# Graph attention and a mixture of experts: the heads written out, and one row factor in place of two

**Profiler page.** The page is one execution under the profiler, slowest core; times in us unless marked ns, Lnnn a source line. Parts: engine busy times, 40 slices in busy tenths (PEclk is TensorE's granted clock), DMA queues, the critical chain, the costliest instruction groups (busy, mean ns, idle before and its releaser), DMA issues.

```text
span 1215.6 us, 37881 instructions
## 1 busy us (share of the span) xinstructions
PE 1061.2 (87%) x15842; PEld 852.8 (70%) x15842; DVE 967.8 (80%) x1631; ACT 792.6 (65%) x700; POOL 139.3 (11%) x126
## 2 busy tenths in 40 slices
PE   2996799898989897979679608999999999999996
PEld 1664799898989897979546407667757766775772
DVE  6996699989898989897599826778778877877860
ACT  4783899989788897968277505456555645655540
POOL 4000000000000000000145160202210220221010
PEclk9998889989999898989889658999999999999998
DMA  6763511010011111120263355766766676676720
GB/s 209 256 236 101 193 38 73 38 38 38 38 38 38 38 38 38 38 81 4 88 200 121 113 199 181 262 220 242 251 230 243 240 260 219 241 251 230 243 79 17
DMA packets 54391, 173.36 MB, mean 143 GB/s; under 512 B 6624, under 2 KB 6624, under 8 KB 44512
## 3 DMA queue, kind: packets, MB, share of 16 engines
q1 hardware_dynamic: 46304, 143.93, 34.4%
q0 software_dynamic: 7952, 27.36, 6.5%
HBM read 151.09 MB, written 20.09 MB: 141 GB/s over the span
## 4 chain that ended last, share of the span: by engine, by line
PE 64%; DVE 17%; issue 7%; ACT 3%; DMA 3%; POOL 2%; DVEq 1%; SPq 0%; ACTq 0%; POOLq 0%
PE psum L1273 19%; PE psum L1284 19%; PE psum L1172 7%; PE psum L1186 7%; PE psum L1173 5%; PE psum L1236 3%; DVE gm L895 3%; ACT gm L649 3%; DVE gm L884 2%; POOL sorted_x L549 2%; DVE gm L891 2%; DVE a_sb L863 1%; DMA adj_in<-in_adj_dram 1%; PE psum L1242 1%; DMA s1row<-s_dram 1%
## 5 line engine op out<-in xcount | busy, mean ns | idle before, releaser
L649 ACT ACTIVATE gm<-s1row,bias_now 128x2048 uint8<-128x2048 f32 x208 | 395.5, 1988 | 60.1 <-PE psum L1173 47.4
L1172 PE MATMUL psum<-bda,gm 128*128 128x99 bf16 x4096 | 316.7, 209 | 7.5 <-DVE gm L895 5.2
L1172 PEld LDWEIGHTS psum<-bda,gm 128*128 128x128 fp8e4 x4096 | 313.8, 98 | 8.8 <-DVE gm L895 5.9
L925 DVE SCALAR_TENSOR_TENSOR w_lo<-stage,w_hi 128x2048 f16<-128x2048 f32 x88 | 201.5, 2291 | 88.3 <-ACT w_hi L663 88.3
L663 ACT ACTIVATE w_hi<-stage 128x2048 f16<-128x2048 f32 x88 | 167.7, 1905 | 114.1 <-DMA stage<-in_L_ffn_w_dram 114.1
L1273 PE MATMUL psum<-xgT,w_hi 128*128 128x256 f16 x1408 | 232.9, 274 | 0.8 <-ACT xgT L715 0.8
L1173 PE MATMUL psum<-bdn,gm 128*128 128x66 f16 x2816 | 232.3, 194 | 0.0
L1173 PEld LDWEIGHTS psum<-bdn,gm 128*128 128x128 fp8e4 x2816 | 218.0, 98 | 0.0
L1284 PE MATMUL psum<-w_hi,hidT 128*128 128x512 f16 x704 | 212.8, 379 | 0.0
L1273 PE MATMUL psum<-xgT,w_lo 128*128 128x256 f16 x704 | 192.7, 274 | 0.0
L1273 PEld LDWEIGHTS psum<-xgT,w_hi 128*128 128x128 f16 x1408 | 138.2, 98 | 19.8 <-ACT xgT L715 1.1
(11 more groups left out here) (190 smaller groups left out, 1373.4 us busy)
## 6 DMA issues: line engine op xcount, KB each, us to landing
stage<-in_L_ffn_w_dram SPq DMA_DIRECT2D x88, 1024.0 KB, 5.1
adj_in<-in_adj_dram SPq DMA_DIRECT2D x16, 1024.0 KB, 5.0
s1row<-s_dram SPq DMA_DIRECT2D x16, 1024.0 KB, 5.5
sorted_x<-zeros POOLq DMA_DIRECT2D x1, 5654.0 KB, 25.4
xg<-sorted_x POOLq DMA_DIRECT2D x11, 514.0 KB, 5.5
x_in<-in_x_dram SPq DMA_DIRECT2D x16, 256.0 KB, 2.6
px<-in_x_dram SPq DMA_DIRECT2D x16, 256.0 KB, 2.8
x_dram<-x SPq DMA_DIRECT2D x16, 256.0 KB, 2.1
```

The costliest lines, as they stand in the source:

```text
L649: act.activation(gm[j][:, :], s1row[hh][:, :], ACT.Relu, bias=bias_now[hh][:, j:j + 1], scale=STEEP).then_inc(step_ready, 1)
L925: dve.scalar_tensor_tensor(lo, stage[c % 2][:, :], SCALE, hi, ALU.mult, ALU.subtract).then_inc(w_lo_done, 1)
L1172: pe.matmul(sums[:, it, 0:WB], gm[j][:, it * P:(it + 1) * P].bitcast(fp8), src_a[:, j, :], start=False, stop=(j == NT - 1), skip_group_che ...
```

**Starting point.**

| | before |
|---|---|
| median of 3 runs | 1218.31 us (1215.58 to 1219.66) |
| the profiled execution | 1217.22 us, span 1215.6 us |
| TensorE busy | 1061.2 us (87%) |
| VectorE busy | 967.8 us (80%) |
| ScalarE busy | 792.6 us (65%) |
| the chain that ended last | PE 64%, DVE 17%, issue 7%, ACT 3%, DMA 3% |

**Computes.**

```python
seq = (x @ W_seq).reshape(N, H, DH)
score1 = jnp.einsum('nhd,d->hn', seq, a1)
score2 = jnp.einsum('nhd,d->hn', seq, a2)
scores = score1[:, :, None] + score2[:, None, :]
scores = jax.nn.leaky_relu(scores, negative_slope=ALPHA)
scores = scores + (1.0 - adj)[None, :, :] * MASK_VAL
attn = jax.nn.softmax(scores, axis=-1)
hidden = jnp.einsum('hij,jhd->ihd', attn, seq).reshape(N, D_IN)
```

**Change tried.** Loops and their dynamic indices are gone from the sixteen heads, on SyncE, ScalarE, VectorE and TensorE. ScalarE reads its bias in place and no longer copies it out for each head. The adjacency bytes hold -1 in fp8 (184) and the step bytes are signed and hold 127, so the AND gives +1 (56), and the XOR gives -1 or -0: the second sum comes out with its sign turned. The negated copy `bdn` is gone, and the sums are scaled by one row factor, the negative ratio of the two, where each had its own.

```diff
-    ONE_FP8 = 56.0
+    fp8, u8, i8 = mybir.dt.float8e4, mybir.dt.uint8, mybir.dt.int8
+    MINUS_ONE_FP8 = 184.0
+    SEVEN_BITS = 127.0
+    RATIO_CAP = 60.0
-    BD_STEPS = 9
+    BD_STEPS = 8
...
-        gm = [sb(f"gm{j}", [P, N], u8) for j in range(NT)]
+        gm = [sb(f"gm{j}", [P, N], i8) for j in range(NT)]
...
 # ScalarE
-            def head(h, hh, p):
-                act.activation(bias_now[hh][:, :], steep_bias[:, :, ds(h, 1)].rearrange("p t a -> p (t a)"), ACT.Copy).then_inc(bias_done, 1)
-                act.wait_ge(bias_done, h + 1)
-                act.wait_ge(s1_loaded[hh], 16 * (p + 1))
+            for h in range(H):
+                act.wait_ge(s1_loaded[h % 2], 16 * (h // 2 + 1))
                 for j in range(NT):
                     if j in ON_DVE:
                         continue
-                    if not isinstance(h, int) or h > 0:
-                        act.wait_ge(g_used, NT * (h - 1) + j + 1)
-                    act.activation(gm[j][:, :], s1row[hh][:, :], ACT.Relu, bias=bias_now[hh][:, j:j + 1], scale=STEEP).then_inc(step_ready, 1)
-
-            head(0, 0, 0)
-            head(1, 1, 0)
-            with act.Fori(1, PAIRS) as p:
-                head(2 * p, 0, p)
-                head(2 * p + 1, 1, p)
+                    at_least(act, g_used, NT * (h - 1) + j + 1)
+                    act.activation(gm[j][:, :], s1row[h % 2][:, :], ACT.Relu, bias=steep_bias[:, j, h:h + 1], scale=STEEP).then_inc(step_ready, 1)
...
 # VectorE
-            dve.tensor_scalar(sa[:, :, :], sx[:, :, :], 1.0 - ALPHA, 0.0, ALU.mult, ALU.min).then_inc(factors, 1)
-            dve.tensor_scalar(sc[:, :, :], sx[:, :, :], ALPHA - 1.0, 0.0, ALU.mult, ALU.min).then_inc(factors, 1)
+            dve.tensor_scalar(sr[:, :, :], sx[:, :, :], ALPHA - 1.0, RATIO_CAP, ALU.mult, ALU.min).then_inc(factors, 1)
...
-                elif k == 7:
-                    dve.wait_ge(bd_chain, done + 6)
-                    dve.tensor_scalar(bdn[b][:, :, :, :], bdt[b][:, :, :, :], -1.0, None, ALU.mult).then_inc(bd_chain, 1)
...
-                    dve.wait_ge(comb, (GROUPS + 2) * h + GROUPS)
-                    dve.tensor_tensor(a_sb[:, :, :], a_sb[:, :, :], fac_a[:, :, ds(h, 1)].to_broadcast([P, NT, C]), ALU.mult).then_inc(comb, 1)
                     dve.wait_ge(group_read, GROUPS * (h + 1))
-                    dve.tensor_tensor(c_sb[:, :, :], c_sb[:, :, :], fac_c[:, :, ds(h, 1)].to_broadcast([P, NT, C]), ALU.mult).then_inc(comb, 1)
+                    dve.tensor_tensor(c_sb[:, :, :], c_sb[:, :, :], fac_r[:, :, h:h + 1].to_broadcast([P, NT, C]), ALU.mult).then_inc(comb, 1)
...
-                        dve.tensor_scalar(gm[j][:, :], s1row[hh][:, :], neg_s2[:, j, ds(h, 1)], ONE_FP8, ALU.is_gt, ALU.mult).then_inc(on_dve, 1)
+                        dve.tensor_scalar(gm[j][:, :], s1row[hh][:, :], neg_s2[:, j, h:h + 1], SEVEN_BITS, ALU.is_gt, ALU.mult).then_inc(on_dve, 1)
...
-            head(0, 0, 0, True, False)
-            head(1, 1, 0, False, False)
-            with dve.Fori(1, PAIRS - 1) as p:
-                head(2 * p, 0, p, False, False)
-                head(2 * p + 1, 1, p, False, False)
-            head(H - 2, 0, PAIRS - 1, False, False)
-            head(H - 1, 1, PAIRS - 1, False, True)
+            for h in range(H):
+                head(h, h == 0, h == H - 1)
...
 # TensorE
-                small, of_small = (others[j], src_t) if j in COMPLEMENT else (gm[j], src_n)
+                small = others[j] if j in COMPLEMENT else gm[j]
...
-            head(0, 0, True)
-            head(1, 1, False)
-            with pe.Fori(1, PAIRS) as p:
-                head(2 * p, 0, False)
-                head(2 * p + 1, 1, False)
+            for h in range(H):
+                head(h, h % 2, h == 0)
```

More of the change, by code:

```diff
@@ L22, in gat_moe_kernel @@
     fp32, fp16, bf16, i32 = mybir.dt.float32, mybir.dt.float16, mybir.dt.bfloat16, mybir.dt.int32
-    fp8, u8 = mybir.dt.float8e4, mybir.dt.uint8
-    ONE_FP8 = 56.0
+    fp8, u8, i8 = mybir.dt.float8e4, mybir.dt.uint8, mybir.dt.int8
+    MINUS_ONE_FP8 = 184.0
+    SEVEN_BITS = 127.0
     ALU = mybir.AluOpType
@@ L82, in sb @@
         def sb(name, shape, dt, offset=None):
-            size = {fp32: 4, i32: 4, fp16: 2, bf16: 2, u8: 1}[dt]
+            size = {fp32: 4, i32: 4, fp16: 2, bf16: 2, u8: 1, i8: 1}[dt]
             for n in shape[1:]:
@@ L117, in gat_moe_kernel @@
         factors_region = at[0]
-        fac_a = sb("fac_a", [P, NT, H], fp32)
-        fac_c = sb("fac_c", [P, NT, H], fp32)
+        fac_r = sb("fac_r", [P, NT, H], fp32)
         routing_region = at[0]
@@ L125, in gat_moe_kernel @@
         fac_d = sb("fac_d", [P, NT, H], fp32)
-        bias_now = [sb(f"bias_now{b}", [P, NT], fp32) for b in range(2)]
         at[0] = max(at[0], 27360)
@@ L136, in gat_moe_kernel @@
         bdt = [sb(f"bdt{b}", [P, NT, QD, C], fp16) for b in range(2)]
-        bdn = [sb(f"bdn{b}", [P, NT, QD, C], fp16) for b in range(2)]
         bw1 = sb("bw1", [P, NT, C], fp32)
@@ L179, in gat_moe_kernel @@
         sx = sb("sx", [P, NT, H], fp32)
-        sa = sb("sa", [P, NT, H], fp32)
-        sc = sb("sc", [P, NT, H], fp32)
+        sr = sb("sr", [P, NT, H], fp32)
         sy = sb("sy", [P, NT, H], fp32)
@@ L290, in gat_moe_kernel @@
         ones_col = sem("ones_col")
-        bias_done = sem("bias_done")
         step_ready, g_ready, g_used = sem("step_ready"), sem("g_ready"), sem("g_used")
@@ L415, in _, with load_row @@
             sp.wait_ge(s1_stored, 16)
-            def load_row(h, b):
-                if not isinstance(h, int):
+            def load_row(h):
+                if h >= 2:
                     sp.wait_ge(g_ready, NT * (h - 1))
[L421 to L430, removed]
+                sp.dma_start(s1row[h % 2][:, :], s1_dram[h, :].partition_broadcast(P)).then_inc(s1_loaded[h % 2], 16)
+            sp.wait_ge(factors, 9)
+            for h in range(H):
+                load_row(h)
             sp.dma_start(wo_f[:, :, :], w_out.rearrange("(c p) n -> p c n", p=P)).then_inc(wo_loaded, 16)
@@ L610, in first_stage @@
                     act.activation(adj8[:, 0:NT // 2, ds(t * P, P)],
-                                   bank[4].bitcast(bf16).rearrange("p (j c) -> p j c", c=P), ACT.Copy, scale=ONE_FP8).then_inc(adjT_a, 1)
+                                   bank[4].bitcast(bf16).rearrange("p (j c) -> p j c", c=P), ACT.Copy, scale=MINUS_ONE_FP8).then_inc(adjT_a, 1)
                 if tile(1):
@@ L629, in _ @@
             pipeline(act, *FIRST_STAGE, first_stage)
-            act.wait_ge(factors, 8)
+            act.wait_ge(factors, 7)
             act.activation(fac_b[:, :, :], sy[:, :, :], ACT.Exp).then_inc(factors_act, 1)
             act.activation(fac_d[:, :, :], sy[:, :, :], ACT.Exp, scale=ALPHA).then_inc(factors_act, 1)
-            act.activation(fac_a[:, :, :], sa[:, :, :], ACT.Exp).then_inc(factors_act, 1)
-            act.activation(fac_c[:, :, :], sc[:, :, :], ACT.Exp).then_inc(factors_act, 1)
-            act.wait_ge(factors_act, 4)
-            def head(h, hh, p):
-                act.activation(bias_now[hh][:, :], steep_bias[:, :, ds(h, 1)].rearrange("p t a -> p (t a)"), ACT.Copy).then_inc(bias_done, 1)
-                act.wait_ge(bias_done, h + 1)
-                act.wait_ge(s1_loaded[hh], 16 * (p + 1))
+            act.activation(fac_r[:, :, :], sr[:, :, :], ACT.Exp).then_inc(factors_act, 1)
+            for h in range(H):
+                act.wait_ge(s1_loaded[h % 2], 16 * (h // 2 + 1))
                 for j in range(NT):
@@ L795, in first_stage @@
                     dve.wait_ge(atr_done, 2 * t + 2)
-                    dve.tensor_scalar(adj8[:, NT // 2:NT, ds(t * P, P)], bank[5].bitcast(bf16).rearrange("p (j c) -> p j c", c=P), ONE_FP8, None, ALU.mult).then_inc(adjT_v, 1)
+                    dve.tensor_scalar(adj8[:, NT // 2:NT, ds(t * P, P)], bank[5].bitcast(bf16).rearrange("p (j c) -> p j c", c=P), MINUS_ONE_FP8, None, ALU.mult).then_inc(adjT_v, 1)
                 if tile(-1):
@@ L819, in _ @@
             dve.tensor_scalar(neg_s2[:, :, :], s_tok[:, :, H:2 * H], -1.0, None, ALU.mult).then_inc(factors, 1)
-            dve.wait_ge(factors_act, 4)
+            dve.wait_ge(factors_act, 3)
             dve.tensor_scalar(fac_d[:, :, :], fac_d[:, :, :], DSCALE, None, ALU.mult).then_inc(factors, 1)
-            dve.tensor_scalar(fac_c[:, :, :], fac_c[:, :, :], 1.0 / DSCALE, None, ALU.mult).then_inc(factors, 1)
+            dve.tensor_scalar(fac_r[:, :, :], fac_r[:, :, :], -1.0 / DSCALE, None, ALU.mult).then_inc(factors, 1)
             dve.wait_ge(vals_done, NT)
             dve.wait_ge(ones_col, 1)
-            dve.wait_ge(factors, 11)
+            dve.wait_ge(factors, 9)
             def make_bd(h, b, k):
                 done = BD_STEPS * h
-                v = vext[:, :, ds(h, 1), :].rearrange("p t a c -> p t (a c)")
+                v = vext[:, :, h, :]
                 if k == 0:
```

(27 more changed lines are left out.)

**After the run.** The kernel now needs 3.6% less time.

| | before | after |
|---|---|---|
| median | 1218.57 us (1215.58 to 1219.66, 4 runs) | 1174.34 us (1172.98 to 1175.18, 4 runs) |
| the profiled execution | span 1215.6 us | 1175.13 us, span 1173.5 us |
| after / before | | 0.964, 95% interval 0.9619 to 0.966 |

The kernel is 44.2 us faster (1218.57 - 1174.34). All of it comes in attention: the first operation behind it (GpSimd's `hn`) starts at 595.67 us before and at 551.41 us after, 44.3 us earlier. What follows takes 619.9 us before and 622.1 us after.

The account below looks back on a forecast made before the run. With TensorE's jump gone, VectorE was to bind attention at 51.3 us per pair of heads, 6.8 less than before; seven pairs give 47.6 us, and 1218.3 less 47.6 is 1171 us, range 1158 to 1188.

Parts of the forecast that it names:

- What a jump costs: TensorE at the two-head loop's jump back in attention: 2.5, 2.18 and 2.55 us lost, together about 7.2 us a pass.
- The first term: TensorE's standstill at the jump back of the two-head loop, put at 2.5 us a pass.
- the step that missed: Attention's two-head loop: a pair of heads takes 51.3 us, 6.8 less than before; seven pairs give 47.6 us.
- the first two heads: Heads 0 and 1 in attention, already outside the loop before the change: claimed to stay as they are.
- VectorE binds next: VectorE in attention, once the jump is gone: 53.56 us of work for two heads less 2.26, leaving 51.3 us.
- its two spared operations: VectorE, each head: negated copy (428 ns) and one multiply by row factors (701 ns) go, 2.26 us a pass.
- The slower rival: TensorE in attention: bringing in new code costs 7.2 us at each of sixteen heads, 115 us, 1283 total; chance of slower 0.03.

**Why the prediction was right, and where it was off.**

The prediction was 1171 us, with a range from 1158 to 1188; measured were 1174.34. **The main cause of the gain is TensorE's jump back in the two-head loop, which is gone.** With TensorE's loop alone put back into the changed kernel it took 1211.40 us, 37.1 us more than the 1174.34; with the loops of the three other engines put back and TensorE written out it took 1172.96 us, no more than without any loop.

- **What a jump costs.** The prediction put it at 7.2 us a pass: 2.5 us of standstill, 2.18 us more behind twelve matmuls, and 2.55 us for the slower matmuls after that. The first term was read from a stretch that began too late; TensorE stands still for 3.55 us, from 354.86 to 358.41, and the whole is 8.3 us. The slower matmuls are the clock: behind the stops it is at 0.50, where TensorE did 22 matmuls in a microsecond instead of 38. This price does not enter the predicted gain, which goes by what VectorE needs once the jump is gone.
- **How many jumps, and what a pass gains: the step that missed.** Seven passes at 6.8 us were to give 47.6 us. The trace of before has six jumps, since the first pass is entered from straight code, and a pass with a jump gained 6.2 us: it took VectorE 57.94 us on average before ((538.55 - 248.83) / 5, from the start of one operation to the same one five passes on) and 51.72 after. By VectorE's timeline the gain in attention is 4.1 us up to the first of these passes, 31.1 us in the five of them (5 x 6.2), and 9.0 us in the rest. That rest holds the sixth jump, whose first stop took 5.9 us where the others took 3.2 to 3.6. The 4.1 us come from heads without a jump: head 1 went from 27.96 to 26.50 us and heads 2 to 4 from 26.8 to 25.86 each, while head 0 became 0.2 us longer, though the prediction left the first two heads as they were. That 47.6 came near the measured 44.2 is in part luck: a pass too many and 0.6 us too much for each stand against gains that it left out.
- **VectorE binds next.** 51.3 us for two heads were predicted, 51.72 measured (25.86 us a head), with VectorE busy 51.24 of 51.80 us. The 0.4 are what its two spared operations were priced too high: they last 0.43 and 0.70 us, 2.26 for two heads, but the next operation starts 0.34 and 0.62 us after them, and what they gave back was 0.94 us a head, 1.88 for two. That VectorE and not TensorE sets the head shows in the kernel written out with the old arithmetic: its two extra operations a head made a head 0.94 us longer and the kernel 15.0 us slower (1189.33 us).
- **The two halves of the change need each other.** The spared operations are worth 5.1 us in the loop (1212.35 us with the new arithmetic and all loops, against 1217.48 before) and 15.0 us in straight code. The loop's end is worth 28.2 us with the old arithmetic (1217.48 - 1189.33) and 38.0 us with the new. Summed from either alone, 33 us would have been expected of both, and 43 came. In a pass with a jump VectorE waits for TensorE, and work taken from it is work that it had time for: such a pass took 57.94 us with the old arithmetic and 57.91 with the new. The jump's own price is hidden in part, too: 8.3 us are lost on TensorE, but in a pass TensorE has only 49.8 us of matmuls at full clock (52.39 us busy, less the 2.55) against VectorE's 51.7, so 6.4 should show (49.8 + 8.3 - 51.7), and with the loop put back on TensorE alone 6.2 did for each of six jumps (37.1 / 6).
- **The slower rival**, that straight code pays the standstill at each head because it has to be brought in, fell: TensorE's waits called "issue" went from 23.6 to 1.7 us. Straight code does have to be brought in, but so does a loop's. In the same 100 us of attention the instruction queue moved 23 packets with the loop and 21 without; over the whole kernel it is 118 with six jumps of TensorE, 110 with two (a body of four heads), 105 with none, so each jump comes with about two packets more. By the Trainium skill, page "Advanced Engine Details and Errata", section "ISA Cache", TensorE holds 128 KB of instructions in lines of 16 KB, each 256 instructions. The trace agrees on the lines: a packet is 1.93 MB / 118 = 16.4 KB, and 2666 matmuls with 2664 weight loads in 100 us of the changed kernel make 5330 / 256 = 20.8 lines, where 21 packets were counted. By that page, as an estimate, a body of two heads, 1376 matmuls with a weight load each and so 2752 such instructions, is 172 KB and cannot be held from one pass to the next; that a body which fits would jump for nothing was not tried.

What stays argued: that in the stops TensorE waits for its instructions. The count of packets speaks for it, and that what it needed from VectorE was there before it stopped. So does the last of the six jumps in the kernel before: its first stop took 5.9 us, with loads keeping the DMA engines busy (share 0.57 during the stop), where the others took 3.2 to 3.6 us at a share of 0.02 to 0.05. No run changed the bringing-in by itself.

**What to carry to other kernels.**

Look at what the engine that sets the pace does at a loop's jump back, count the jumps (one fewer than passes, where the first pass is entered straight), and add to the standstill what the clock loses behind it. A loop may stay on the other engines: on SyncE, ScalarE and VectorE it cost nothing here, and on TensorE a body of four heads in place of two took 26 of the 37 us away (1211.40 to 1185.27) while it kept a loop. Price work that is taken off an engine in the schedule that the other half of a change leaves, not in the one before, and by the time from its start to the next operation's.

**What the runs showed of the hardware that had not been expected.**

VectorE's own jump back cost nothing that shows, though VectorE sets the pace: with the loops put back on it, ScalarE and SyncE the kernel took 1172.96 us, against 1174.34 without, and VectorE was busy 98.93 of 100 us. And code without a jump can run dry as well: with TensorE's loop put back with a body of four heads, TensorE stood still for 2.18 us at 503 us in the middle of a body, while loads of 1.25 MB of weights and biases held the DMA engines busy (share 0.75 from 501.00 to 505.40 us). The kernels with TensorE written out have one such stop each of over a microsecond, called "issue", and it too comes during or just behind these loads: 1.1 us in the changed kernel (share 0.81 from 492.00 to 498.05 us), 1.5 us with the old arithmetic (0.87 from 505.00 to 511.15), 1.7 us with the three other loops put back (0.73 from 492.00 to 498.90). That the instructions waited behind the loads is argued from this agreement; no run took the loads away.
